# An eight-core transformer kernel: the early steps of its second attention made whole, four heads to a step, with their denominators between the value outputs

**Profile.** One profiled execution on the slowest core, in us unless ns is written; L12 is line 12 of the kernel. 1 busy time (PEld: TensorE's weight loads), 2 busy tenths in 40 slices (PEclk: granted clock), 3 DMA queues, 4 the chain that ended last, 5 costly groups with the idle time before them and its releaser, 6 DMA issues.

```text
span 239.4 us, 4995 instructions; the slowest of 8 cores (236.8 to 239.4 us)
## 1 busy us (share of the span) xinstructions
PE 222.2 (93%) x1986; PEld 149.2 (62%) x1987; DVE 147.9 (62%) x270; ACT 138.5 (58%) x236; POOL 97.9 (41%) x132
## 2 busy tenths in 40 slices
PE   8979998999999999999999979969958999999894
PEld 3654567877999757677999837525524444444543
DVE  5754689963311688898266361560269999899242
ACT  2316586767200389977323636464269998799340
POOL 4103069985571135465058281053056748020000
PEclk9999999999999999999999995985599999999999
DMA  5868899956990000000000003300000000000000
GB/s 164 248 167 198 171 287 270 161 180 135 211 186 6 0 3 0 3 1 3 3 0 3 0 12 96 91 3 0 0 0 0 3 1 3 0 3 0 3 0 22
DMA packets 12694, 15.78 MB, mean 66 GB/s; under 512 B 864, under 2 KB 9600, under 8 KB 12288
## 3 DMA queue, kind: packets, MB, share of 16 engines
q1 hardware_dynamic: 12672, 15.46, 27.0%
HBM read 12.50 MB, written 2.97 MB: 65 GB/s over the span
## 4 chain that ended last, share of the span: by engine, by line
PE 73%; ACT 10%; DVE 8%; POOL 4%; issue 3%; DVEq 0%; ACTq 0%
PE ps L765 13%; PE ps L1066 8%; PE ps L755 6%; PE ps L1028 5%; PE ps L702 5%; PE ps L697 4%; PE ps L872 4%; PE ps L719 3%; PE ps L666 3%; PE ps L858 3%; ACT arena L1298 3%; ACT arena L1303 3%; PE ps L635 3%; PE ps L824 2%; PE ps L733 2%
## 5 line engine op out<-in xcount | busy, mean ns | idle before, releaser
L1678 DVE RECIPROCAL arena<-ps 128x257 f32<-128x257 f32 x26 | 44.4, 1755 | 9.5 <-PE ps L1028 9.3
L765 PE MATMUL ps<-wvo,arena 128*128 128x128 f32 x256 | 31.5, 279 | 0.0
L765 PEld LDWEIGHTS ps<-wvo,arena 128*128 128x128 f32 x256 | 29.5, 192 | 1.6 <-issue 0.9
L1066 PE MATMUL ps<-arena,pt 128*64 128x257 f32 x208 | 28.3, 392 | 0.5 <-ACT arena L1303 0.5
L505 POOL TENSOR_TENSOR sm<-sm,mx 128x512 f32<-128x512 f32 x16 | 16.7, 1044 | 29.3 <-DVE mx L1458 29.0
L1298 ACT ACTIVATE arena<-ps 128x771 f32<-128x771 f32 x26 | 21.1, 812 | 4.4 <-PE ps L1028 4.4
L1471 DVE COPY arena<-ps 128x512 f32<-128x512 f32 x16 | 10.9, 687 | 19.3 <-PE ps L755 19.3
L534 POOL TENSOR_TENSOR pt<-late 128x192 f32<-128x192 f32 (+2 forms) x32 | 19.0, 628 | 8.9 <-PE ps L1066 7.0
L1028 PE MATMUL ps<-xw,kbuf 32*128 32x257 f32 x208 | 19.1, 438 | 3.6 <-ACT arena L1298 3.6
L1303 ACT ACTIVATE arena<-arena 128x771 f32<-128x771 f32 x26 | 22.0, 847 | 0.7
L1066 PEld LDWEIGHTS ps<-arena,pt 128*64 128x64 f32 x208 | 12.7, 136 | 12.8 <-issue 7.3
(11 more groups left out here) (193 smaller groups left out, 397.7 us busy)
## 6 DMA issues: line engine op xcount, KB each, us to landing
rm<-relative SPq DMA_DIRECT2D x12, 256.0 KB, 6.3
xw<-normalised SPq DMA_DIRECT2D x4, 512.0 KB, 11.1
relative<-fbuf SPq DMA_DIRECT2D x6, 264.0 KB, 3.0
rest_in<-in_rest SPq DMA_DIRECT2D x1, 1545.5 KB, 16.7
band<-in_band SPq DMA_DIRECT2D x1, 1028.0 KB, 9.2
xw<-rotated SPq DMA_DIRECT2D x8, 128.5 KB, 2.9
rm<-relative SPq DMA_DIRECT2D x8, 128.0 KB, 3.5
arena<-in_value SPq DMA_DIRECT2D x1, 1024.0 KB, 10.7
```

The source lines that it names most:

```text
L765: mm = t.matmul(ps[:, Y_BANKS[c * 2 + k // 2], (k % 2) * P:(k % 2 + 1) * P], zh[:, h, k * P:(k + 1) * P], wvo[:, h, :], start=(h == 0), st ...
L1066: mm = t.matmul(ps[h * D:(h + 1) * D, Z_BANKS[pair], 0:NQ], wf[:, quad % 2, r, jb].rearrange("p a d -> p (a d)"), r_buf[:, s % BLK, r, :], ...
L1678: d.reciprocal(r_buf[:, s % BLK, ACT_ROWS, :], ps[:, DVE_BANKS[s % 2], 0:NQ]).then_inc(r_dve, 1)
```

**Timings so far.**

| | before |
|---|---|
| median of 3 runs | 241.5 us (240.52 to 241.79) |
| profiled execution, its own time | 241.23 us |
| its span, slowest core | 239.4 us (the 8 cores: 236.8 to 239.4) |
| granted TensorE clock, mean of that core | 0.956 |
| TensorE matmul busy | 222.2 us (93%) |
| VectorE busy | 147.9 us (62%) |
| ScalarE busy | 138.5 us (58%) |
| GpSimd busy | 97.9 us (41%) |

**Reference program.**

```python
x = x + attn_a(layernorm(x), ...)      # 16 heads of 64, band of +-16 tokens
x = x + ffn(layernorm(x), ...)         # token shift, sigmoid gate, square(relu)
x = x + attn_b(layernorm(x), ...)
x = x + ffn(layernorm(x), ...)

def attn_b(x, w_qkv, b_qkv, w_out, b_out):           # H = 16 heads, hd = 8
    q, k, v = split(x @ w_qkv + b_qkv)
    q = elu(q) + 1
    k = elu(k) + 1
    rot_q, rot_k = rope(q), rope(k)
    attn_num   = einsum('bhid,bhjd->bhij', rot_q, rot_k)
    attn_denom = einsum('bhid,bhjd->bhij', q, k)
    out = einsum('bhij,bhjd->bhid', attn_num / attn_denom, v)
    return out @ w_out + b_out
```

**Modification.**

- An early step is whole: `early_den` computes four heads into banks 1 to 4 and `early_z` sums four heads; there are six of each. On ScalarE each has one logarithm of 4 x 257 columns (`early_log`) and one exponential of the same size.
- All six `early_den` stand between the halves of the second chunk's `values_out`; the six `early_z` follow, between the work of units 1 and 2. The feed-forward of unit 1 moves to banks 5 and 6 to make room, and the first `early_z`, which writes those banks, waits for its gate.
- `den(0)` stands ahead of `turn_mid(2)` and `project(2)`, `den(1)` and `z(0)` behind them; four matmuls on a buffer of zeros (`stay_warm`) stand ahead of `den(2)`. The VectorE reciprocal of the first steps keeps to one bank.
- The orders of ScalarE, VectorE and GpSimd follow; `park_sums`, the copies of the sums of quad 1's early steps, stand together ahead of unit 2's gate; the rotation and the features of unit 2 are split, the first of its blocks alone; two `output` matmuls of a quad stand up to two steps earlier.

```diff
-UNIT_BANKS = [(3, 4), (3, 4), (0, 7)]
+UNIT_BANKS = [(3, 4), (5, 6), (0, 7)]
+MID_BANKS = [(3, 4), (3, 4), (0, 7)]
...
+WARM_LATE = 4
...
+        divisor_bank = lambda s: DVE_BANKS[s % 2 if s >= 3 else 0]
...
-            rotation(1)
-            unit_features(1, 0, 1)
-            rotation(2)
-            unit_features(2, 0, 1)
-            for quad in range(QUADS - 1):
-                g.wait_ge(z_ps, 2 * quad + 2)
-                if quad + 2 < QUADS:
-                    features(quad + 2, 0, BLK)
-                gather(2 * quad)
-                gather(2 * quad + 1)
+            rotation(1, 1, 0, 2)
+            unit_features(1, 1, 0, 0, 2)
+            unit_features(1, 1, 1, 0, 2)
+            rotation(2, 2, 0, 1)
+            unit_features(2, 2, 0, 0, 1)
+            rotation(3, 2, 1, 3)
+            unit_features(3, 2, 0, 1, 3)
+            unit_features(3, 2, 1, 0, 3)
+            g.wait_ge(z_ps, 2)
+            features(2, 0, BLK)
+            gather(0)
+            gather(1)
+            gather(2)
+            gather(3)
+            features(3, 0, BLK)
+            gather(4)
+            gather(5)
 
...
-                    mm = t.transpose(ps[:, UNIT_BANKS[u][0], k * P:(k + 1) * P], xh[:, at.start + k, :], ident[:])
+                    mm = t.transpose(ps[:, MID_BANKS[u][0], k * P:(k + 1) * P], xh[:, at.start + k, :], ident[:])
...
             def early_den(i):
 
-                step, pair = divmod(i, 2)
-                quad, kb = EARLY[step]
+                quad, kb = EARLY[i]
                 if i == 0:
                     t.wait_ge(key_kept, 1)
                     t.wait_ge(mq_first, 1)
                     t.wait_ge(qp_swap, 1)
+                    t.wait_ge(b_v, 1)
+                    t.wait_ge(ze_ev, 2 * NS - 1)
+                    t.wait_ge(zo_ev, 2 * NS - 1)
                 if quad in MQ_OF:
                     t.wait_ge(mq_later, MQ_OF[quad])
                 need(t, e_ln, i)
-                for h in range(2):
-                    r = 2 * pair + h
+                for r in range(ROWG):
                     rows = slice(r * P // ROWG, (r + 1) * P // ROWG)
-                    mm = t.matmul(ps[:, EARLY_BANK + h, 0:NQ], kT[rows, kb * P:(kb + 1) * P], mq[rows, quad, :], start=True, stop=True)
+                    mm = t.matmul(ps[:, EARLY_BANK + r, 0:NQ], kT[rows, kb * P:(kb + 1) * P], mq[rows, quad, :], start=True, stop=True)
                 mm.then_inc(e_den, 1)
 
             def early_z(i):
 
-                step, pair = divmod(i, 2)
-                quad, kb = EARLY[step]
+                quad, kb = EARLY[i]
                 parks = quad == EARLY[0][0]
                 t.wait_ge(e_inv, i + 1)
                 t.wait_ge(wf_done, WF_OF[quad, 0])
-                if not parks and kb == 0:
-                    t.wait_ge(parked, pair + 1)
-                for h in range(2):
-                    r = 2 * pair + h
-                    mm = t.matmul(ps[h * D:(h + 1) * D, Z_BANKS[pair], 0:NQ], wf[:, quad % 2, r, kb].rearrange("p a d -> p (a d)"),
-                                  r_early[:, step, r, :], start=(kb == 0), stop=(parks and kb == 2))
-                if parks and kb == 2:
-                    mm.then_inc(zp_ps, 1)
+                if i == 0:
+                    t.wait_ge(f_ls, 2)
+                    t.wait_ge(f_gate, 2)
+                for pair in range(2):
+                    if not parks and kb == 0:
+                        t.wait_ge(parked, pair + 1)
+                    for h in range(2):
+                        r = 2 * pair + h
+                        mm = t.matmul(ps[h * D:(h + 1) * D, Z_BANKS[pair], 0:NQ], wf[:, quad % 2, r, kb].rearrange("p a d -> p (a d)"),
+                                      r_early[:, i, r, :], start=(kb == 0), stop=(parks and kb == 2))
+                    if parks and kb == 2:
+                        mm.then_inc(zp_ps, 1)
...
             c = 1
             turn_mid(0)
             weigh_values(c, 5)
-            values_out(c, 0, range(NP_, H))
             project_queries(0)
             project(0)
+            values_out(c, 0, range(NP_, H))
             weigh_values(c, 6)
-            values_out(c, 1)
+            turn_keys(0)
             project_queries(1)
             weigh_values(c, 7)
-            turn_keys(0)
+            values_out(c, 1, range(NP_))
+            early_den(0)
+            values_out(c, 1, range(NP_, H))
+            early_den(1)
             t.wait_ge(x1_done, 3)
             values_out(c, 2, range(NP_))
-            t.wait_ge(b_v, 1)
+            early_den(2)
+            t.wait_ge(ze_ev, NC * NS)
+            t.wait_ge(zo_ev, NC * NS)
             turn_in(1)
             values_out(c, 2, range(NP_, H))
-            early_den(0)
+            early_den(3)
+            gate_key(1)
             values_out(c, 3, range(NP_))
-            gate_key(1)
-            early_den(1)
+            early_den(4)
+            value(1)
             values_out(c, 3, range(NP_, H))
+            early_den(5)
             early_z(0)
-            value(1)
-            early_den(2)
+            t.wait_ge(e_ln, len(EARLY))
+            turn_mid(1)
             early_z(1)
+            t.wait_ge(x1_done, 4)
             turn_in(2)
-            early_den(3)
+            project(1)
+            gate_key_mixed()
             early_z(2)
-            early_den(4)
-            t.wait_ge(x1_done, 4)
-            gate_key_mixed()
+            value(2)
             early_z(3)
-            turn_mid(1)
-            early_den(5)
+            turn_keys(1)
             early_z(4)
-            project(1)
-            value(2)
-            early_den(6)
             early_z(5)
-            early_den(7)
-            turn_keys(1)
-            early_den(8)
-            turn_mid(2)
-            early_z(6)
-            early_den(9)
-            early_z(7)
-            early_den(10)
-            early_z(8)
-            project(2)
-            early_den(11)
-            early_z(9)
-            early_z(10)
-            early_z(11)
 
             def den(s):
 
                 quad, jb = LATE[s]
                 need(t, ln_done, s)
-                need(t, r_dve, s - 1)
+                need(t, r_dve, s if s < 3 else s - 1)
                 if s == 0:
-                    t.wait_ge(e_ln, 2 * len(EARLY))
-                if s < 3:
-                    t.wait_ge(key_kept, 2 if s < 2 else 3)
-                    t.wait_ge(b_v, 2 if s == 0 else 3)
+                    t.wait_ge(key_kept, 2)
+                    t.wait_ge(b_v, 2)
+                if s == 2:
+                    t.wait_ge(key_kept, 3)
+                if s == 3:
+                    t.wait_ge(b_v, 3)
                 if jb == 0 and quad:
                     t.wait_ge(mq_later, MQ_OF[quad])
                 for r in range(ROWG):
                     rows = slice(r * P // ROWG, (r + 1) * P // ROWG)
-                    bank = ACT_BANK + r if r < ACT_ROWS else DVE_BANKS[s % 2]
+                    bank = ACT_BANK + r if r < ACT_ROWS else divisor_bank(s)
                     mm = t.matmul(ps[:, bank, 0:NQ], kT[rows, jb * P:(jb + 1) * P], mq[rows, quad, :], start=True, stop=True)
                     if r == ACT_ROWS - 1:
                         mm.then_inc(den_a, 1)
...
+            OUTPUT_AT = {QUAD_ENDS[q] + 5 - q + k: 2 * q + k for q in range(QUADS - 1) for k in range(2)}
+
             den(0)
+            turn_mid(2)
+            project(2)
             den(1)
-            for s in range(STEPS_B):
-                if 2 <= s < STEPS_B - 2:
+            z(0)
+            turn_keys(2)
+            t.wait_ge(b_v, len(UNITS))
+            stay_warm(idle_late, WARM_LATE, 0)
+            den(2)
+            z(1)
+            for s in range(2, STEPS_B):
+                if s + 1 < STEPS_B and s == 2:
+                    den(3)
+                if s + 2 < STEPS_B:
                     den(s + 2)
                 z(s)
-                if s == 0:
-                    turn_keys(2)
-                if s < 2:
-                    den(s + 2)
-                for q in range(QUADS - 1):
-                    if s in (QUAD_ENDS[q] + 5, QUAD_ENDS[q] + 6):
-                        output(2 * q + s - QUAD_ENDS[q] - 5)
+                if s in OUTPUT_AT:
+                    output(OUTPUT_AT[s])
             last_outputs()
...
+            def early_log(i):
+
+                a.wait_ge(e_den, i + 1)
+                a.activation(r_early[:, i], ps[:, EARLY_BANK:EARLY_BANK + ROWG, 0:NQ], ACT.Ln).then_inc(e_ln, 1)
+
             def early_inverse(i):
 
-                step, pair = divmod(i, 2)
-                v = r_early[:, step, 2 * pair:2 * pair + 2, :]
-                a.wait_ge(e_den, i + 1)
-                a.activation(v, ps[:, EARLY_BANK:EARLY_BANK + 2, 0:NQ], ACT.Ln).then_inc(e_ln, 1)
                 a.wait_ge(e_ln, i + 1)
-                a.activation(v, v, ACT.Exp, scale=-1.0).then_inc(e_inv, 1)
+                a.activation(r_early[:, i], r_early[:, i], ACT.Exp, scale=-1.0).then_inc(e_inv, 1)
...
```

(115 more changed lines are left out.)

**Estimate beforehand.** VectorE was taken to pace the final loop and TensorE to bound the stretch ahead of it: 241.5 - 4.1 - 3.5 + 2.0 = 235.9, say 236 us, with 230 to 242 us in 8 of 10 cases.

**After the run.** Run time went down by 7.5%.

The changed kernel takes 223.7 us (median of 4 runs, 223.37 to 224.09) against 241.64 us for the kernel before (median of 4, 240.52 to 243.56). The ratio is 0.925, 95% interval 0.919 to 0.931. That is 17.9 us, where 5.5 were forecast. The profiled core's span fell from 239.4 to 221.6 us. In a few executions the cores of one die run at a lower clock and the time is some per cent longer; every ratio here leaves these out, while a median over all executions of a kernel can hold one.

What follows compares the result with a forecast made beforehand.

Steps and rivals of the forecast that it cites:

- The loop is paced by VectorE and is left alone, so it can gain only by starting sooner: Final loop: 26 VectorE reciprocals of 1.755 us fill 44.4 us, only 9.5 us idle before them; gain only from earlier start.
- Whole steps take 4.1 us of TensorE away: Ahead of the loop: twelve pairs, about 8.4 us, become six four-head steps, 4.3 us; saves 4.1 us at full clock.
- Moving the denominators forward charges 2 us of new idle time to unit 2's chain: Six denominators moved into second chunk's outputs leave less filling for unit 2's chain waits; costs 2 us of idle.
- the 3.6 us of added work: Moved denominators put about 3.6 us more TensorE work ahead of the sum that starts unit 2's chain.
- the way to 244 us: Unit 2's chain: TensorE waits, half clock lasts longer, loop starts later, 244 us; slower by over 0.5% given 0.16.
- Order and a shorter half-clock stretch give 3.5 us together: Ahead of the loop's third step: unit 2's keys come sooner and half clock is somewhat shorter; saves 3.5 us together.
- the 10 us that two rows of 5 us showed: Half-clock TensorE work at 145 to 150 and 165 to 170 us, about 10 us, the basis for the clock estimate.

**Why the gain was 17.9 us and not 5.5.**

The gain has two parts. The third denominator of the final loop, which needs the keys of the last unit, starts at 162.2 instead of 178.7 us; from it to the end little changes. The larger part, about 12 us, is there at equal clock: less TensorE work, and above all a last unit's chain without filling in it: from its second-norm turn to the third denominator it takes 6.2 us, and in the old order at full clock 13.5 us. The smaller part, about 6 us, is the half clock. The kernel before, with eighteen matmuls on zeros in its gaps and its order untouched, ran at full clock (0.997 to 1.000) and took 235.4 us against 241.4 us beside it: 5.9 us (4.6 to 7.2) is the clock, net of what the zeros add. From there to the 223.7 us of the changed kernel, 11.7 us, is work and order; that the two make 17.6 and not 17.9 us is the difference between two timings of the kernel before, 241.4 and 241.6 us. The size of each part is measured; within the larger one, two of its pieces are. The spans of one profiled core each divide the gain further (a turn is counted from the two of its three transposes that came last where the first stood apart, 0.7 us ahead of them):

| stretch, us | before | before, zeros in its gaps | after |
|---|---|---|---|
| start to second-norm turn of unit 0 | 115.6 | 116.5 | 116.0 |
| to second-norm turn of unit 2 | 44.3 | 42.0 | 40.0 |
| to the loop's third denominator | 18.8 | 13.5 | 6.2 |
| to the end | 60.7 | 60.6 | 59.4 |
| span | 239.4 | 232.7 | 221.6 |

Step by step, as the prediction had it:

- **The loop is paced by VectorE and is left alone, so it can gain only by starting sooner.** Held. There are 26 reciprocals of 1.755 us before and after. Idle time before them fell from 9.5 to 4.5 us, and the stretch from the third denominator to the end only from 60.7 to 59.4 us.
- **Whole steps take 4.1 us of TensorE away.** Held in size. At full clock a pair of heads takes 0.70 us and four heads 0.72 us. Issued as pairs again, the changed kernel took 230.0 us, 6.3 us more (5.6 us by the ratios to the kernel before, timed beside each); 3.8 us of that are the six extra pairs, about 1.0 us is a wait for the last logarithm that this order brought, and the rest is not fully explained. The mechanism is the one that the Trainium skill gives under "TensorE: Matmul & The Clock Gate", in "The mechanism" of its part on packing small matmuls: tiles in different row groups overlap. This case's trace agrees, 8 records in 0.72 us against 4 in 0.70 us.
- **Moving the denominators forward charges 2 us of new idle time to unit 2's chain.** Wrong in sign. The outputs did end later (142.2 us after, 137.8 us before); the 3.6 us of added work put down for this is five whole denominators at 0.72 us, without taking off the two pairs, 1.4 us, that had stood there before. But the filler placed there had been in the chain's way later on. The turn of unit 2 came at 156.0 instead of 159.8 us. From the turn of unit 0 to the loop's third denominator TensorE waited 2.4 us in all, before 6.3 us, and the first weighted sum, which now needs unit 1's gate, did not wait for it. So the way to 244 us, with less filler and a longer half clock, was not taken: the clock was 0.999.
- **Order and a shorter half-clock stretch give 3.5 us together.** This is the step that failed, and it holds about 9 of the 12.4 us by which the forecast was off; the 2 us charged above hold most of the rest. Each of the two, 5.9 us for the clock and about 7 us for the order (the 12 us without some 5 us for the pairs), is larger than the sum put down for both.
  - The clock: the estimate let a part of the half-clock stretches remain. All of it went, for 5.9 us as timed. Before, the half clock lasted from 143.3 to 150.1 us and from 160.3 to 174.0 us, about 20 us and not the 10 us that two rows of 5 us showed.
  - The order: with the zeros in the old order, unit 2's turn and the third denominator are 13.5 us apart, in the new order 6.2 us; about 1 us of the difference is that three pairs of heads stood there. In the old one, three early sums and two pairs of denominators stood between turn and projection, and four more early items, with the first two denominators and the first weighted sum of the loop, between projection and keys. With just two early sums and one denominator put back between turn and projection the changed kernel took 226.8 us, 3.1 us more (2.8 us by the same ratios), for 2.5 us of filling; on the core that kept full clock the way from turn to third denominator grew by 2.7 us. The prediction priced TensorE's total of work; it did not follow the last unit's projection and keys through the list of what stood ahead of them, as the kernel's own list allowed.

What holds the clock is shown in part. Before, it fell to 0.50 (1.2 GHz) 1.3 us behind the end of a wait of 1.65 us and again behind waits of 0.63, 0.85 and 0.41 us with little work between. Two of these waits, and twelve matmuls at half clock that take 1.60 us at full clock, in TensorE's timeline of the kernel before:

```profile
141.94 0.66 PE L774 MATMUL ps<-ident,fbuf 128*128 128x128 f32 x2 [1.65 <-DVE fbuf L1508]
...
159.83 0.58 PE L814 MATMUL ps<-ident,fbuf 128*128 128x128 f32 x2 [0.41 <-DVE fbuf L1508]
...
165.82 2.93 PE L824 MATMUL ps<-rest_in,x 128*128 128x128 f32 x12
```

With two waits of 2.1 to 2.4 us put into the changed kernel, by work of no use on VectorE, the half clock came back: 231.3 us with the gaps open, 228.5 us with zeros in them. Waits of 0.5 us did not bring it back. The four matmuls on zeros that the change adds are not needed for it: without them the time is 224.8 us and the clock 0.993 to 1.000, and what it lost on the profiled core it lost between 60 and 80 us, far ahead of them. The Trainium skill says in "TensorE: Matmul & The Clock Gate", "What's actually happening", that the gate follows how busy the engine has been of late; the traces agree in that the falls follow stretches of idle time. The length of a wait by itself does not tell all of it. In the profiled execution the first of the two added waits brought the half clock on all eight cores; the second did so on three, behind 2.11 us, and not on the five where it was 2.36 us. With twelve zeros in the old order one core fell to half clock behind waits of no more than 0.70 us and pairs of heads, and another did not. What else counts was not settled.

The split of the 12 us is open to some us. The pairs and a part of the filling were each undone alone, for 6.3 and 3.1 us by the medians and 5.6 and 2.8 us by the ratios, and the first includes about 1.0 us of its own making. That leaves 3 to 5 us for the rest of the order and for what was changed on ScalarE, VectorE and GpSimd, which was not run by itself.

**To carry to other kernels.**

Where a late loop waits for the last of several units, follow that unit's chain through the engine's list and count what stands between its links. Filling belongs inside its waits, ahead of the link that waits, not behind it; put behind it here, 2.5 us of filling cost 2.7 us. Where the profile shows a half clock in a stretch that bounds the kernel, matmuls on zeros in the gaps ahead of it are a cheap way to learn what the clock is worth there, before or beside any change of order.

**What was not expected of the hardware.**

- Two waits put into the changed kernel did not act alike. The first, of 2.3 us, brought a half-clock stretch of 3.4 us on all eight cores. The second brought one of 3.5 to 6.8 us on three cores, behind 2.11 us, and none on the five others, behind 2.36 us. The two stretches before the change, behind shorter waits, lasted about 7 and 14 us. The mean clocks were 0.978 to 0.990 against 0.955 to 0.964.
- With the same program the cores fell differently: with twelve matmuls on zeros in the old order the eight cores had clocks of 0.984 to 1.000. Their spans, 231.4 to 235.7 us, do not follow the clock alone: the slowest core had 0.993 and was already 4.3 us behind the fastest at the first-norm turn of unit 2.
